# Edge tiles gathered four at a time and visited again at block borders: a graph attention layer on one core

## The chip, the cores and the metric

The kernel runs on one core of one Trainium2 chip. The metric is device time in microseconds (us) of one launch. In the text PE is TensorE, DVE is VectorE, ACT is ScalarE, POOL is GpSimd and SP is SyncE.

## The reference

For 6,250 nodes of 256 features and 100,000 edges, sorted by destination:

```
xn   = layernorm(x)
h    = xn @ W                              # 8 heads of 32
e    = leaky_relu(a_src[src] + a_dst[dst], 0.2)
p    = exp(e - max over the edges into dst)
gnn  = segment_sum(p / denom[dst] * h[src], dst) + bias
mix  = linear attention of xn, feature map elu + 1, 8 heads
x1   = x + gnn + mix
out  = x1 + ffn(layernorm(x1))             # two of 8 experts, picked once for all nodes
```

The destinations are drawn as `dst = int(6250 * u**2)` with u uniform, then sorted, so low-numbered nodes have many more edges than high-numbered ones.

## The kernel before

**Tiles and steps.** Nodes lie in 49 blocks of 128, edges in 784 tiles of 128 (`ET`, the last ones padded). A step takes one edge tile and one block of destinations. A tile with edges on both sides of a block border is taken twice, so there are 784 + 48 = 832 steps (`STEPS`). Steps go in quads of four, and four quads make a body: 208 quads, 52 bodies (`BODIES`).

**A quad.** POOL gathers four tiles of 264 numbers for each edge from the table in HBM with one indirect DMA a step (`gathers`, L596), also where the step takes the same tile again; it goes on into a place of the 16-tile ring `gath` when the quad that used it is summed. ACT makes two sets of one-hot matrices: `away[1]` and `oh` (edge by destination, L707 and L717), `away[0]` and `oht` (destination by edge, L714 and L720). PE picks the destination's scores with `oht` (`spread_ad`, L966: float32, 16 columns). DVE makes the scores (`score_and_add`: L1333, L1336, L1339), ACT their exponentials (`p_of`: L725, L727, L728), DVE multiplies the gathered rows in place (`weigh`, L1311). PE sums the rows by destination (`sum_up`, L976: four products, each in a PSUM bank of its own), and DVE adds the four banks, one after the other, to the block of `acc` that each step belongs to (L1321).

**What lies between the quads.** The linear attention runs in the same loop as hooks: in bodies 0 to 25 keys and values (`kv_h0`, L985 and L987; `kv_h2`, L997 and L1002; on DVE `kv_h1` and L1355), then once `m_stage` (L1361 to L1370 on DVE), and from body 26 on queries (`att_h0` L1034, `att_h1` L1042, `att_h2` L1051, `att_h3` L1060 and L1062 on PE; L1376, L1382, L1383, L1389, L1395 on DVE), one pair of node blocks a body for 24 pairs and a last block.

**Ahead of the loop.** `x` is normalized, turned and projected; ACT writes the table rows (L668), SP stores them in 13 pieces (`store_table`, L427) between the stores of `xn`. The last piece stands behind the store of `dst_rows` (L435) on SP. A count of borders by comparisons gives each step its tile; POOL then gathers the rows of `dst_pad` and `src_pad` (7 + 7 indirect DMAs, L551), DVE casts and shifts them (L1257 to L1263), PE turns them (`turn_rows`, L906). The first gather of the loop waits for the last piece of the table (`stored`).

**Behind the loop**, from L1471 on, come the division, the second normalization, the choice of experts and the experts' products. The change doesn't touch them.

All orders are written out by hand; each engine waits on counting semaphores. At the head of each body PE and DVE load 16 registers with the blocks of its 16 steps (`blocks_of`).

## Time and profile before

| | us |
|---|---|
| median of 3 runs | 1575.73 |
| lowest and highest of them | 1570.1, 1580.62 |
| the profiled execution, its own time | 1574.23 |
| its span (first to last instruction) | 1572.4 |

The profile is of that one execution; starts are counted from its first instruction. The mean granted clock of TensorE over the span is 0.904 of full speed.

### The profile page before, as it was taken

Reading aid. Unit: us, or ns where it says so; the run is one execution under the profiler, and the core shown is the slowest. Engines: PE = TensorE matmul, PEld = TensorE weight load, DVE = VectorE, ACT = ScalarE, POOL = GpSimd, SP = SyncE. Lnnn points to the kernel's source line nnn. Section 1 sums busy time; section 2 is a strip of 40 time slices with the busy share of each in tenths; the row PEclk is TensorE's granted clock in tenths of the full one; section 3 lists DMA queues with packets and bytes.
Section 4 is the critical chain, followed back from the end, with each engine's and each line's share of the span. In section 5 each row is a group of like instructions: output and inputs, shape, how many; then the busy total and the mean of one; then the engine's idle time right before and its main releaser. Section 6 shows DMA issues by size and latency. Waiting matters only on the chain.

```text
span 1572.4 us, 29242 instructions
## 1 busy us (share of the span) xinstructions
PE 1414.5 (90%) x6481; PEld 1082.3 (69%) x6482; DVE 977.1 (62%) x2574; ACT 998.8 (64%) x2754; POOL 977.8 (62%) x1095
## 2 busy tenths in 40 slices
PE   8868898989889998888999999999967999999998
PEld 6646776777777776677877777777733567566665
DVE  7546766667666766677768677677788424333242
ACT  3677877778777877688778778778737221211211
POOL 4757777777777777677777777777757323323231
PEclk9978999889898988899789789788889999999999
DMA  9845555555555555455555555555510200000000
GB/s 273 292 136 142 150 147 145 146 146 149 147 146 147 149 144 143 110 147 149 141 143 150 135 145 147 141 144 146 141 39 1 71 17 20 20 17 23 13 23 19
DMA packets 118173, 184.93 MB, mean 118 GB/s; under 512 B 23034, under 2 KB 91262, under 8 KB 118110
## 3 DMA queue, kind: packets, MB, share of 16 engines
q0 software_dynamic: 40384, 113.43, 27.7%
q1 hardware_dynamic: 47806, 43.86, 8.9%
q10 hardware_dynamic: 29952, 27.28, 7.5%
q8 instruction: 13, 0.21, 0.1%
q14 instruction: 18, 0.15, 0.0%
HBM read 164.81 MB, written 20.48 MB: 118 GB/s over the span
## 4 chain that ended last, share of the span: by engine, by line
PE 69%; DMA 11%; DVE 10%; issue 5%; POOL 4%; DVEq 1%; ACT 0%; SPq 0%; POOLq 0%
PE bank L976 23%; PE bank L1155 11%; PE bank L1165 11%; DMA work<-table,idx 10%; PE bank L966 8%; PE bank L997 4%; PE bank L1062 4%; DVE acc L1321 3%; PE bank L1034 3%; PE bank L987 2%; POOL work L596 1%; PE bank L1002 1%; DVE work L1458 1%; POOL work L551 1%; DVE acc L1451 1%
## 5 line engine op out<-in xcount | busy, mean ns | idle before, releaser
L596 POOL DMA_INDIRECT work<-table,idx x832 | 786.4, 945 | 279.0 <-issue 267.2
L976 PE MATMUL bank<-work 128*128 128x264 f32 x1664 | 499.5, 448 | 102.7 <-DVE acc L1321 97.3
L976 PEld LDWEIGHTS bank<-work 128*128 128x128 f32 x1664 | 311.4, 209 | 234.7 <-issue 109.8
L1321 DVE TENSOR_TENSOR acc<-acc,bank 128x264 f32 x832 | 356.9, 429 | 42.1 <-PE bank L976 0.9
L707 ACT ACTIVATE work<-iota_f,dl 128x128 f32<-128x128 f32 x832 | 263.4, 389 | 1.1 <-issue 1.1
L966 PEld LDWEIGHTS bank<-aa,work 128*128 128x128 f32 x1664 | 249.4, 215 | 20.9 <-issue 2.1
L1311 DVE TENSOR_TENSOR work<-work,bank 128x1024 f32<-128x1024 f32 x208 | 251.0, 1207 | 2.3 <-ACT bank L727 2.3
L855 ACT ACTIVATE work<-bank,work 128x512 f32<-128x512 f32 (+1 forms) x104 | 68.8, 661 | 268.4 <-PE bank L1155 268.0
L966 PE MATMUL bank<-aa,work 128*128 x1664 | 225.8, 269 | 0.8 <-ACT work L720 0.8
L1333 DVE TENSOR_TENSOR work<-work,bank 128x32 f32<-128x32 f32 x208 | 38.9, 187 | 231.0 <-PE bank L966 136.7
L725 ACT ACTIVATE work<-work 128x32 f32<-128x32 f32 x208 | 47.3, 227 | 212.0 <-DVE work L1339 211.6
L1155 PE MATMUL bank<-xT,work 128*128 (+1 forms) x416 | 172.0, 572 | 0.7 <-DVE work L1528 0.7
L1165 PE MATMUL bank<-work 128*128 128x256 f32 (+1 forms) x784 | 171.9, 378 | 0.0
L1165 PEld LDWEIGHTS bank<-work 128*128 128x128 f32 (+1 forms) x784 | 147.8, 189 | 26.9 <-issue 5.7
L714 ACT ACTIVATE work<-work,place 128x512 f32<-128x512 bf16 x208 | 149.2, 717 | 0.0
L717 ACT ACTIVATE work<-work,ones 128x512 f32<-128x512 f32 x208 | 147.0, 707 | 0.7 <-PEq L951 0.7
L720 ACT ACTIVATE work<-work,ones 128x512 f32<-128x512 f32 x208 | 146.9, 706 | 0.0
L640 POOL TENSOR_TENSOR work<-work,half 128x1 f32<-128x1 f32 x49 | 35.3, 721 | 172.9 <-DVE work L1556 169.2
L1155 PEld LDWEIGHTS bank<-xT,work 128*128 128x128 f32 x416 | 77.2, 192 | 88.4 <-issue 87.7
L1549 DVE TENSOR_TENSOR work<-bank,work 128x256 f32<-128x256 f32 x49 | 20.8, 425 | 163.7 <-PE bank L1165 163.2
L634 POOL TENSOR_TENSOR work<-work 128x256 f32<-128x256 f32 x49 | 35.7, 729 | 78.9 <-DVE work L1541 78.9
L1062 PE MATMUL bank<-m_sb,work 128*128 128x256 f32 x196 | 66.7, 479 | 0.0
(215 smaller groups left out, 1544.9 us busy)
## 6 DMA issues: line engine op xcount, KB each, us to landing
work<-dst_rows ACTq DMA_DIRECT2D x208, 128.0 KB, 3.4
work<-table,idx POOLq DMA_INDIRECT x832, 3.0
table<-work SPq DMA_DIRECT2D x12, 528.0 KB, 5.7
xn_d<-acc SPq DMA_DIRECT2D x6, 1024.0 KB, 7.4
work<-xn_d SPq DMA_DIRECT2D x24, 256.0 KB, 3.3
work<-in_x_dram SPq DMA_DIRECT2D x24, 256.0 KB
out_dram<-work SPq DMA_DIRECT2D x48, 128.0 KB, 1.7
acc<-in_x_dram SPq DMA_DIRECT2D x4, 1024.0 KB, 12.1
```

The source lines that it names most:

```text
L596: pool.indirect_dma_start(out=gath[:, j, :], out_offset=None, in_=table[:, :], in_offset=bass.IndirectOffsetOnAxis(ap=idx[:, j:j + 1], axi ...
L707: last = act.activation(away[1][:, t, :], iota_f[:], ACT.Abs, bias=dl[:, bass.ds(QUAD * q + t, 1)], scale=-1.0)
L714: act.activation(away[0], dlr[:, QUAD * (j % 4):QUAD * (j % 4) + QUAD, :], ACT.Abs, bias=place[:], scale=-1.0).then_inc(dlr_used, 1)
L717: act.activation(oh[j % 4], away[1], ACT.Relu, bias=ones[:, 0:1], scale=-1.0).then_inc(oh_made, 1)
L720: act.activation(oht[j % 2], away[0], ACT.Relu, bias=ones[:, 0:1], scale=-1.0).then_inc(oht_made, 1)
L966: last = pe.matmul(bank[2 if j % 2 == 0 else 7][:, o:o + 16], oht[j % 2][:, t, :], aa[:, 8:][:, bass.ds(b[t], 16)], start=True, stop=True)
L976: last = pe.matmul(bank[SUMS[t]][:, 0:ROW], oh[j % 4][:, t, :], gath[:, 4 * (j % 4) + t, :], start=True, stop=True)
L1062: last = pe.matmul(o, qn[:, m * 2 * P + t * P:m * 2 * P + t * P + P], m_sb[:, m, :], start=False, stop=(m == C - 1))
L1155: last = pe.matmul(bank[k % 4][:, 0:n], w1s[:, e, c, j * P:j * P + P], xTv[:, c, bass.ds(4 * P * g, n)], start=(c == 0), stop=(c == C - 1))
L1165: last = pe.matmul(bank[4 + t][0:min(P, n - t * P), 0:D], hT[:, k, t * P:min(t * P + P, n)], w2s[:, k, :], start=(k == 0), stop=(k == EJ - 1))
L1311: dve.tensor_mul(h, h, p_bank(j).unsqueeze(3).broadcast_to([P, QUAD, HEADS, FH])).then_inc(weighed, 1)
L1321: dve.tensor_add(sums, sums, bank[SUMS[t]][:, 0:ROW]).then_inc(added[t], 1)
```

## The change

A lot is four edge tiles. It is gathered once, and a step now takes one lot and one block of destinations: a lot with a border in it is taken again for the next block from where it lies. There are 196 lots (`NQ`) and 196 + 48 = 244 steps (`STEPS`), 61 bodies of four steps.

- POOL (`gathers`): 784 indirect DMAs in place of 832, into a ring of four lots; a lot's place is free when its last step is weighed. SP tells this on with `lot_free`, and `arrived` when a lot has landed (`lots`). The sources come to `idx` by DMA from SP (`stage`), 16 tiles at a time, in place of ACT's copies (L733).
- PE: the four products of a step are summed in one bank (two banks take turns). The picked scores are three bfloat16 parts that are added up (`parts`, 48 columns, one bfloat16 pass in place of float32). The sum of the keys is a column of ones on `xg` (257 columns), and L1002 goes. Four register loads a body, not 16.
- DVE: one `add` a step, not four. `weigh` writes to a buffer of its own, `wgt`. New are `whole_ad` (a reduction of the three parts, 192 numbers from PSUM to 64) and `one_hot_of_dst` (512 numbers, bfloat16 in and out), which takes the place of ACT's L714 and L720; `kv_h2`'s add goes. Twelve registers a body come from one joint table.
- ACT: L714, L720 and L733 go; it issues the loads of `xg` and `xr` that SP issued.
- Hooks of the queries lie in three of four bodies.
- Ahead of the loop: sources are loaded straight (no indirect gather), cast by POOL and turned after pair 20 of the projection (`turn_srcs`); destinations are 8 indirect DMAs, turned once the projection is done. SP issues the first two loads of `idx` and the store of `dst_rows` ahead of the last two pieces of the table. DVE makes more tables (`tables_of_steps`) and splits the scores in three parts.

The core of the diff:

```diff
-STEPS = ET + NT - 1
-BODIES = STEPS // BODY
+NQ = ET // QUAD
+STEPS = NQ + NB
+BODIES = STEPS // 4
...
+            def stage(g, h):
+                sp.dma_start(idx[:, BODY * h:BODY * h + BODY], srci[:, bass.ds(BODY * g, BODY)]).then_inc(idx_in[h], 16)
+
             for g in range(6):
                 store_xn(g)
                 store_table(2 * g)
+                if g == 5:
+                    sp.wait_ge(srci_made, 1)
+                    stage(0, 0)
+                    stage(1, 1)
+                    sp.wait_ge(dlb_made, 1)
+                    sp.dma_start(dst_rows.rearrange("(c p) e -> p c e", p=P), dlb).then_inc(dst_rows_out, 16)
                 store_table(2 * g + 1)
+            store_table(QUADS)
             store_xn(6)
-            sp.wait_ge(dlb_made, 1)
-            sp.dma_start(dst_rows.rearrange("(c p) e -> p c e", p=P), dlb).then_inc(dst_rows_out, 16)
-            store_table(QUADS)
...
+            def lots(g, h, more=True):
+                last = steps_of_lots(4 * g - 4, 4)
+                for j in range(4):
+                    sp.wait_ge(weighed, last[j])
+                    sp.sem_inc(lot_free, 1)
+                    sp.wait_ge(got[(j + 2) % 4], QUAD * 16 * g + (QUAD * 16 if j >= 2 else 0))
+                    sp.sem_inc(arrived, 1)
+                    if j == 1 and more:
+                        stage(g + 1, 1 - h)
...
+            def gathers(g, h, lots=range(4)):
+                for j in lots:
+                    pool.wait_ge(idx_in[h], 16 * (g // 2) + 16 if isinstance(g, int) else 16 * g[1] + 16)
+                    if g != 0:
+                        pool.wait_ge(lot_free, 4 * (g if isinstance(g, int) else g[0]) + j - 3)
+                    settle(pool)
+                    for t in range(QUAD):
+                        pool.indirect_dma_start(out=gath[:, QUAD * j + t, :], out_offset=None, in_=table[:, :],
+                                                in_offset=bass.IndirectOffsetOnAxis(ap=idx[:, BODY * h + QUAD * j + t:BODY * h + QUAD * j + t + 1], axis=0)).then_inc(got[j], 16)
...
-                    last = pe.matmul(bank[2 if j % 2 == 0 else 7][:, o:o + 16], oht[j % 2][:, t, :], aa[:, 8:][:, bass.ds(b[t], 16)], start=True, stop=True)
+                    last = pe.matmul(bank[4][:, 48 * t:48 * t + 48], oht[j % 2][:, t, :], parts[:, bass.ds(b, 48)], start=True, stop=True)
...
-                    pe.wait_ge(added[t], q + 4 if t < QUAD - 1 else q + 5)
-                    last = pe.matmul(bank[SUMS[t]][:, 0:ROW], oh[j % 4][:, t, :], gath[:, 4 * (j % 4) + t, :], start=True, stop=True)
+                    last = pe.matmul(bank[SUMS[j % 2]][:, 0:ROW], oh[j % 4][:, t, :], wgt[j % 2][:, t, :], start=(t == 0), stop=(t == QUAD - 1))
...
+            def one_hot_of_dst(q, j, u):
+                dve.wait_ge(dlr_in[j % 4], 16 * u + 16)
+                if after(q, 2):
+                    dve.wait_ge(ad_made, q - 1)
+                dve.tensor_scalar(oht[j % 2], dlr[:, QUAD * (j % 4):QUAD * (j % 4) + QUAD, :], place[:], None, ALU.is_equal).then_inc(oht_made, 1)
+
+            def whole_ad(q, j):
+                dve.wait_ge(ad_made, q + 1)
+                of = bank[4][:, 0:QUAD * 48].rearrange("p (t s k) -> p t k s", t=QUAD, s=3)
+                dve.tensor_reduce(ads_bank(j), of, AX_X, ALU.add).then_inc(ads_made, 1)
...
+            def body(i, hooks):
+                places = places_of(4 * i + 2, 4)
                 for j in range(4):
                     q = 4 * i + j
+                    b, at, lots_in = places[j]
+                    add(q, j, b)
+                    if there(q + 2):
+                        score(q + 2, j + 2, at, lots_in)
+                    if there(q + 3):
+                        whole_ad(q + 3, j + 3)
+                    if there(q + 5):
+                        one_hot_of_dst(q + 5, j + 1, i + (j + 5) // 4)
                     if j in hooks:
                         hooks[j]()
+                    if there(q + 2):
+                        weigh(q + 2, j + 2, at)
```

PE's body is `sum_up(q + 1)`, `spread_ad(q + 4)`, hook; ACT's is `one_hot_far(q + 4)`, `p_of(q + 2)`, `one_hots(q + 4)`, `load_dlr(q + 8)`, hook. `score` waits for `arrived` and for its own small results, `weigh` for `p_made` and for the sum of two steps before (`summed`).

## Rows read from the trace of the kernel before

**Rows 1.** The page: busy time of each engine; shares of the chain that ended last
```profile
PE 1414.5 (90%) x6481; PEld 1082.3 (69%) x6482; DVE 977.1 (62%) x2574; ACT 998.8 (64%) x2754; POOL 977.8 (62%) x1095
...
PE 69%; DMA 11%; DVE 10%; issue 5%; POOL 4%; DVEq 1%; ACT 0%; SPq 0%; POOLq 0%
```
**Rows 2.** The gather's line: count, ns min/median/max, first and last start
```profile
L596 POOL DMA_INDIRECT work<-table,idx x832: 940/946/977, 90.5 to 1150.4; - x167
```
**Rows 3.** Timeline of POOL: start, us, what, idle before; a plain gather, the longest pause
```profile
640.49 0.94 POOL L596 DMA_INDIRECT work<-table,idx  x1 [5.64 <-issue]
...
1132.95 0.95 POOL L596 DMA_INDIRECT work<-table,idx  x1 [0.30 <-issue]
```
**Rows 4.** Timeline of ACT behind the attention's one-time stage
```profile
636.40 0.23 ACT L725 ACTIVATE work<-work 128x32 f32<-128x32 f32 x1 [8.98 <-DVE work L1339]
```
**Rows 5.** Timeline of PE, bodies of the second half, pieces at full clock
```profile
1033.80 0.63 PE L1051 MATMUL bank<-ident,work 128*128 128x128 f32 x4
...
1037.72 1.06 PE L1042 MATMUL bank<-kb,work 128*128 128x8 f32 x8
...
1050.02 1.97 PE L1034 MATMUL bank<-xT,wqs 128*128 x8
...
1143.98 0.27 PE L1060 MATMUL bank<-bsum_parts,part_ones 65*128 65x256 bf16 x1
...
1144.95 0.27 PE L1060 MATMUL bank<-bsum_parts,part_ones 65*128 65x256 bf16 x1
...
1145.93 1.94 PE L976 MATMUL bank<-work 128*128 128x264 f32 x8
...
1147.71 0.96 PE L966 MATMUL bank<-aa,work 128*128 x8
```
**Rows 6.** DVE: one add (page), one score and weighing, one attention piece (timeline)
```profile
L1321 DVE TENSOR_TENSOR acc<-acc,bank 128x264 f32 x832 | 356.9, 429 | 42.1 <-PE bank L976 0.9
...
1036.19 0.68 DVE L1389 TENSOR_TENSOR work<-work,bank 128x512 f32<-128x512 f32 x1
...
1150.25 0.18 DVE L1333 TENSOR_TENSOR work<-work,bank 128x32 f32<-128x32 f32 x1
...
1151.41 1.22 DVE L1311 TENSOR_TENSOR work<-work,bank 128x1024 f32<-128x1024 f32 x1 [0.53 <-ACT bank L727]
```
**Rows 7.** DVE by shape, ahead of the loop: nearest kin of the two new operations
```profile
L1273 DVE TENSOR_REDUCE work<-aa 128x8 f32<-128x392 f32 x1 | 1.1, 1114 | 2.3 <-POOL aa L547 2.3
...
L1263 DVE CAST work<-work 128x896 bf16<-128x896 f32 x1 | 0.6, 626 | 0.0
...
L1277 DVE TENSOR_REDUCE work<-bank 16x1 f32<-16x128 f32 x1 | 0.3, 278 | 0.5 <-PE bank L941 0.5
```
**Rows 8.** The page: one of ACT's pieces that go, in every quad
```profile
L720 ACT ACTIVATE work<-work,ones 128x512 f32<-128x512 f32 x208 | 146.9, 706 | 0.0
```
**Rows 9.** Second half of the loop: us, busy of each engine, PE's clock, DMA
```profile
640.00:1150.00 510.00, 474.65 (x2343) 392.46 (x2344) 375.56 (x927) 412.49 (x1222) 377.00 (x399) 0.87 0.55 142
```
**Rows 10.** Timeline of the end of the set-up: turning, last table piece, first gather
```profile
76.38 1.76 PE L906 MATMUL bank<-ident,work 128*128 128x128 f32 x7 [6.92 <-DVE work L1259]
...
86.81 0.61 SPq L427 DMA_DIRECT2D table<-work  x1
...
90.46 0.97 POOL L596 DMA_INDIRECT work<-table,idx  x1 [4.51 <-DMA table<-work]
```
**Rows 11.** Timeline of POOL and DVE at 49 and 58 us: gathers beside normalizing
```profile
49.09 3.62 POOL L551 DMA_INDIRECT work<-dst_pad,work  x1 [0.18 <-issue]
...
49.18 2.66 DVE L1202 TENSOR_SCALAR acc<-acc,work 128x256 f32<-128x256 f32 x8
...
58.20 2.76 DVE L1202 TENSOR_SCALAR acc<-acc,work 128x256 f32<-128x256 f32 x8 [2.85 <-POOL work L516]
...
58.54 1.04 POOL L551 DMA_INDIRECT work<-dst_pad,work  x1 [0.18 <-issue]
```
**Rows 12.** Timeline: the last instruction of the loop on DVE
```profile
1162.42 0.42 DVE L1397 TENSOR_TENSOR xT<-bank,work 128x256 f32<-128x256 f32 x1
```

More of the change, by code:

```diff
@@ L364, in blocks_of, with places_of, steps_of_lots, after @@
                 skip_runtime_bounds_check_because="a block is the sum of NB comparisons, times width")[1]
+        def places_of(k, n):
+            v = nc.values_load_multi_w_load_instructions(
+                of_step[0:1, bass.ds(3 * k, 3 * n)], engines=[mybir.EngineType.DVE], min_val=0, max_val=NB * ROW,
+                skip_runtime_bounds_check_because="a block's place, a lot's place and a lot's number plus one")[1]
+            return [(v[3 * t], v[3 * t + 1], v[3 * t + 2] & 255) for t in range(n)]
+        def steps_of_lots(k, n):
+            v = nc.values_load_multi_w_load_instructions(
+                lot_out[0:1, bass.ds(k, n)], engines=[mybir.EngineType.SP], min_val=0, max_val=1024,
+                skip_runtime_bounds_check_because="a lot's number and that of the borders up to it, plus one")[1]
+            return [x & 255 for x in v]
+        def after(k, n):
+            return not isinstance(k, int) or k >= n
+        def there(k):
+            return not isinstance(k, int) or k < STEPS
         def p_bank(j):
             return bank[2 if j % 2 == 0 else 7][:, P_AT:P_AT + QUAD * HEADS].rearrange("p (t k) -> p t k", t=QUAD)
+        def ads_bank(j):
+            return bank[2 if j % 2 == 0 else 7][:, ADS_AT:ADS_AT + QUAD * 16].rearrange("p (t k) -> p t k", t=QUAD)
         def rows_of(t, i, n=1):
@@ L462, in _ @@
+            sp.wait_ge(src_padded, 32)
+            for j in range(2):
+                sp.wait_ge(got[j], QUAD * 16)
+                sp.sem_inc(arrived, 1)
+            with sp.Fori(0, NG16 // 2 - 1) as u:
+                lots(2 * u + 1, 1)
+                lots(2 * u + 2, 0)
+            lots(NG16 - 2, 1)
+            lots(NG16 - 1, 0, more=False)
+            for j in range(2, 4):
+                sp.wait_ge(got[j], QUAD * 16 * NG16)
+                sp.sem_inc(arrived, 1)
             picks = []
@@ L760, in att_h1, with body @@
                          rq[:, 0:w * HEADS].unsqueeze(2).broadcast_to([P, w * HEADS, FH])).then_inc(rqx_made, 1)
-            def body(i, early, late, left=2):
+            def body(i, early, late):
                 for j in range(4):
@@ L1303, in _ @@
-            dve.sem_inc(ksum_added, 2)
+            then(dve.scalar_tensor_tensor(out=aav[:, :, 16:24], in0=sm, scalar=SLOPE, in1=sm, op0=ALU.mult, op1=ALU.max))
+            left = aav[:, :, 8:24]
+            for k in range(3):
+                cast = dve.tensor_copy(partv[:, :, 16 * k:16 * k + 16], left)
+                if k < 2:
+                    then(cast)
+                    then(dve.tensor_sub(left, left, partv[:, :, 16 * k:16 * k + 16]))
+            cast.then_inc(shift_ready, 1)
+            dve.wait_ge(zeroed, 7)
```

518 lines of the change are left out of this document (266 added, 252 removed).

## Prediction

> **What bounds the kernel now.** I read the page's busy shares first, then the chain, then the gather's own line and POOL's timeline. The shares name PE (90%), and so does the chain (69%) [rows 1]. Neither settles it. POOL shows 62%, but its gathers run from 90.5 to 1150.4 us [rows 2], and a plain one is 0.95 us with 0.30 us of issue ahead of it, 1.25 us from start to start [rows 3]. 831 such intervals are 1039 us of the 1060 us between first and last gather. Only 21 us are left for all pauses, the longest 5.64 us [rows 3]. So the loop's length is POOL's queue, whatever the busy share says. PE is close behind: 474.65 us busy of 510 in the second half, at a granted clock of 0.87, between 1.2 and 2.4 GHz [rows 9]. The loop ends at 1162.8 us [rows 12]; what follows is not touched.
>
> **Gathers.** 48 fewer at 1.25 us: 60 us off the queue. The limit, if POOL stays the bound, is 784 x 1.25 = 980 us.
>
> **The start.** The first gather begins at 90.46, released by the last table piece, issued at 86.81 [rows 10]. PE had stood 6.92 us waiting for DVE's cast of the gathered rows, with pairs still to project [rows 10]. In the new order the turning of the sources needs no gather, and that of the destinations comes behind the last projection, so PE's 6.9 us go and one of the two turnings (1.76 at its longest) leaves the path; one stays inside it. I take 7.5 us: first gather at 83. Against it, SP now waits for `srci_made` and `dlb_made` and issues three DMAs ahead of the last two pieces; the destination gathers run from 49 us on, some by 58 [rows 11], so I estimate `dlb` near 73, ahead of the last projections. If that cover fails, the 7.5 us are lost (bounds 0 and 9). The three-part split is five DVE instructions more on the way to the first `spread_ad`; the new first scores move from 99 us by less than the gathers do, and the queue has four lots of room.
>
> **How many steps meet how many lots.** With dst = 6250 u^2, edges below node n are 100,000 sqrt(n/6250), so border b lies at lot 27.95 sqrt(b) and step 27.95 sqrt(b) + b. The keys' part is 104 steps: sqrt(b) = 3.33, 93 lots. The queries' part is 140 steps on 103 lots. A lot costs POOL 5.0 us, so a step is worth 5.0/1.12 = 4.5 us there in the first part, and 5.0/1.36 = 3.7 us in the second, from 4.0 at its start down to 3.4. Here lies the point: the compute engines keep their cost for a step, and there are 36 steps more.
>
> **PE per step.** `sum_up` stays: eight float32 matmuls, 1.78 us to the next piece at full clock [rows 5]. Its pauses for the four adds go. `spread_ad` was 0.96 us [rows 5]. It becomes four bfloat16 matmuls of 48 columns. Nearest rows: half of the eight float32 ones is 0.48; the 256-column bfloat16 one is 0.27, by columns 0.05 each, 0.2 for four. I take 0.4, nearer to the row of the same narrow product. Hooks of a queries' body: 1.97 + 1.06 + 0.63 + twice 0.97 (from 1143.98 to 1144.95) = 5.6 us [rows 5]. A hooked body is 4 x 2.18 + 5.6 = 14.3 us at full clock, 16.5 us at 0.87; an unhooked one 8.7 to 10.
>
> **DVE per step.** One add of 0.43 in place of four; a score of 0.63 (1150.25 to the 0.53 us wait ahead of 1151.41); `weigh` 1.21 to 1.22 [rows 6]. `whole_ad` reduces 192 numbers from PSUM: bounds 0.28 (the reduction of 128 from PSUM) and 0.55 (1.11 us for 392 with a stride) [rows 7]; I take 0.35, nearer to the PSUM row. `one_hot_of_dst` has 512 numbers: the cast of 896 is 0.63, by length 0.36; bounds 0.2 and 0.6 [rows 7]. Sum 3.0, with gaps 3.1 us; an unhooked body with its register loads 12.8 us. Queries' hooks add 3 x 0.68 + 0.42 = 2.5 us [rows 6]: 15.3 us a hooked body. The 0.53 us wait for ACT is now covered by the two new operations; if ACT is late it costs up to 0.5 a step.
>
> The row of L1263, a cast that writes bfloat16, shows 0.70 ns a number. The Trainium skill (VectorE: DVE Perf Modes, "The perf-mode tier table") lets a bfloat16 SBUF `tensor_scalar` run four numbers a cycle; an estimate from that page for 512 numbers is 0.3 us, which would take 0.06 us off a step.
>
> **ACT per step.** 412 us for 100 quads is 4.1 us; L720 and the equally long L714 (0.71 each) go [rows 8, 9]: 2.7 us, below DVE. Behind its new waits for landed `xg` and `xr` places (it issues those loads) stand only its own next one-hots, made four steps ahead.
>
> **SP.** `lots` chains `lot_free` and `arrived` in one order. A free place is told only after the next lot but one has landed or the next is weighed; with 15 us of gathers between, I cost it at nothing. Without that cover it is one landing, about 3 us, a lot.
>
> **The sum.** First gather 83; 93 lots x 5.0 = 465; 8 us from landing to the weighed step: 556. PE at 12 to 13 us of work and DVE at 13 us in a body that POOL makes 18 long: all hidden there. The one-time stage keeps scores away for 9 us [rows 4]; before, POOL lost 5.64 of it [rows 3], now the compute engines lose 10: 566. The queries' part: of 35 bodies 25.5 have hooks. There PE (14.3 to 16.5) and DVE (15.3) are level and hand over to each other each step, so I take 16.8; 25.5 x 16.8 + 9.5 x 12.8 = 428 + 122 = 550 us, against 103 x 5.0 = 515 for POOL. The loop ends at 1116, 47 us earlier; 1574.2 - 47 = 1527. The profiled execution is 1.5 us under the median of the runs shown, so I give 1528. From here POOL is no longer what the loop waits for in its second half.
>
> **Rival 1: POOL stays the bound to the end.** It speaks for it that a hooked body at PE's full clock is 14.3 us, and that the four bodies together may average under 515/35 = 14.7 us. Then the last gather is at 83 + 980 + 10 us of pauses = 1073, the end 15 us behind: 1088, 75 us off, 1498. Against it: the clock was 0.87 here with PE 93% busy [rows 9].
>
> **Rival 2: compute steps cost their upper bounds.** `whole_ad` 0.55, `one_hot` 0.6, and twelve register loads on DVE that aren't hidden: DVE 14.5 us unhooked, 17 hooked, 18 with handovers: 25.5 x 18 + 9.5 x 14.5 = 597. The loop ends at 1163: no change, 1575.
>
> **Rival 3, slower: DVE and POOL shut each other out.** A gather at 49.09 took 3.62 us, 2.68 longer than a plain one, exactly beside eight DVE operations from SBUF to SBUF lasting 2.66 us, 0.33 for each [rows 11]. `one_hot_of_dst` is the first of this kind in the loop, 244 times. At 0.33 each the queue gets 81 us longer: 1061 us, as before. DVE in turn waits behind a running gather: half of 0.94 in 76% of cases, 0.36 us a step. Then the keys' part ends at 83 + 465 + 34 + 8 + 10 = 600, and the queries' part takes 25.5 x 17.8 + 9.5 x 14.2 = 589: 1189, 26 us later, 1601. It decides from 0.28 us of queue for each one-hot (68 us gained / 244), alone with POOL. Against it: an equal run of eight at 58.20 left the gather at 58.54 at 1.04 us, 0.1 more [rows 11]; the 3.62 is the first indirect DMA of the kernel, and may be that. The row first, then the rule: the Trainium skill (SBUF — State Buffer, "Who interferes with whom") says a two-port DVE operation and GpSimd's descriptor writing exclude each other, whoever starts first. By that rule this rival holds; the second run of rows 11 disagrees, the first agrees.
>
> **Rival 4: the sources staged ahead bring nothing**, as `dlb_made` comes late and the last table pieces queue behind it: 7.5 us of the gain go, 1536.
>
> **How the numbers follow.** A run-to-run spread of 10 us among three makes 1% (16 us) about what a measurement can tell from no change. Forecast 0.50 (own range 1510 to 1555); rival 1 0.17; rival 2 0.17; rival 3 0.10; rival 4 0.06. Faster by over 1% is under 1560: forecast, rivals 1 and 4 nearly whole: 0.70. Within 1%: rival 2 and the tail of the forecast: 0.19. Slower: rival 3 and a little of rival 2: 0.11. The range runs from 1500, most of rival 1, to 1580, rival 2 whole.
>
> **What would show it.** Gathers 1.25 us apart with pauses under 1% up to about 565 us, then pauses that add up to 30 us or more, released by SP or DVE; first gather at 83; L966's successor near 0.4 us a step; `whole_ad` near 0.35 and one-hots near 0.36; PE's clock 0.85 to 0.9 in both halves. Gathers longer than 0.95 us or one-hots of 0.6 to 1.3 us would show rival 3; a gather queue without pauses to the end rival 1. Wrong altogether I would be if PE's clock fell to its lower level for long stretches, as its work per us shrinks in the first part: at 1.2 GHz throughout, the 14.3 us of a hooked body would be up to 28.6.

## The result, and the profile after

The changed kernel takes 1504.28 us (median of 4 runs, 1501.45 to 1511.21) beside 1574.74 us (4 runs) for the kernel before: ratio 0.9548, 95% interval 0.9516 to 0.958, 70 us faster. The forecast of 1528 us was 24 us too high. The outer range of 1500 to 1580 held the time; the forecast's own range, 1510 to 1555, to which half of the chances went, did not, and rival 1's 1498 lay nearer. The profiled execution took 1504.04 us with a span of 1501.9 us.

Four rows show where the time came from. They answer to [rows 2], [rows 10] and [rows 12]: the gather's line in the source view (count, ns min/median/max, first and last start), its pauses by releaser, the first gather, and the last add of the loop.

```profile
L656 POOL DMA_INDIRECT work<-table,idx x784: 940/946/1316, 83.0 to 1078.4; - x196
...
L656 POOL DMA_INDIRECT work<-table,idx x784 | 743.0, 948 | 256.5 <-issue 228.6 <-SPq L503 24.4 <-DMA table<-work 3.1
...
83.02 1.04 POOL L656 DMA_INDIRECT work<-table,idx  x1 [3.14 <-DMA table<-work]
...
1091.82 0.43 DVE L1438 TENSOR_TENSOR acc<-acc,bank 128x264 f32 x1 [2.07 <-PE bank L1062]
```

The loop ends at 1092.25 us, 70.6 us before the 1162.8 of [rows 12]. The account: 48 gathers fewer at 1.25 us are 60.0; the first gather starts 7.4 us earlier; 783 intervals of 1.25 us are 978.8 of the 995.4 us between first and last gather, so the pauses are 16.6 us where they were 21, 4.6 less (with the rounding of 1.25), and some 15 of them come after 570 us; and the last gather is followed by 13.9 us of loop, 1.5 more than before. 60.0 + 7.4 + 4.6 - 1.5 = 70.5. What follows the loop is as long as it was. The 7.4 us are those of one profile on each side: among the runs below with an unchanged set-up the first gather starts between 79.7 and 83.0 us.

The page of the changed kernel, as [rows 1]: PE fell from 90% of the span to 83%, DVE kept its share, and the chain now changes engines.

```profile
PE 1247.2 (83%) x5888; PEld 927.3 (62%) x5889; DVE 953.5 (63%) x2599; ACT 829.5 (55%) x2419; POOL 928.9 (62%) x1043
...
PE 38%; issue 17%; DVE 14%; POOL 12%; DMA 9%; ACT 4%; DVEq 4%; ACTq 1%; SPq 1%; POOLq 0%
```

The two parts of the loop differ: the keys' part, up to body 25, and the queries' part from body 26 on. Below are the windows 80:540 and 540:1080 (us, busy us of PE, weight loads, DVE, ACT, POOL, granted clock, DMA share, GB/s), to be held against [rows 9]. In the first PE has 337 us of work in 460; in the second 449 in 540, at a clock of 0.96 where the second half had 0.87 before.

```profile
80.00:540.00 460.00, 337.28 (x1625) 255.80 (x1625) 291.71 (x744) 283.30 (x881) 346.13 (x365) 0.88 0.60 152
540.00:1080.00 540.00, 449.41 (x2483) 362.11 (x2482) 428.47 (x1129) 394.00 (x1266) 396.89 (x420) 0.96 0.61 152
```

The waits of the same kernel (engine, line, releaser, us, times, longest), for 100:540 and 575:1080: in the keys' part DVE's score waits for landed lots (SP's `arrived`); in the queries' part that wait is no longer among the long ones. There DVE's first add of a body waits for "issue", which I read as its own queue at work.

```profile
DVE work L1420 <- SPq L505: 77.8, 56, 2.7
```
```profile
DVE acc L1438 <- issue: 42.2, 27, 2.1
DVE acc L1438 <- PE bank L1062: 21.1, 13, 2.5
```

What DVE's queue does there is in the chain from 599.97 us on: 1.46 us in L388, the load of twelve registers, and 1.32 us of issue behind it. The timeline of DVE shows the same hole from outside: weighing ends at 601.68, the add begins 1.57 us later.

```profile
600.22 1.46 DVEq L388
601.68 1.32 issue
```
```profile
600.47 1.21 DVE L1431 TENSOR_TENSOR work<-work,bank 128x1024 f32<-128x1024 f32 x1
603.25 0.43 DVE L1438 TENSOR_TENSOR acc<-acc,bank 128x264 f32 x1 [1.57 <-issue]
```

The prices of the new operations (lines of DVE in the page; PE's two from the lines of 80:1095 and the timeline):

```profile
L1410 DVE TENSOR_SCALAR work<-work,place 128x512 bf16<-128x512 bf16 x244 | 92.7, 380 | 0.2 <-issue 0.2
L1415 DVE TENSOR_REDUCE bank<-bank 128x64 f32<-128x192 f32 x244 | 87.5, 359 | 1.8 <-PE bank L1052 1.8
```
```profile
593.47 0.26 PE L1052 MATMUL bank<-parts,work 128*128 x4
...
795.71 3.34 PE L1062 MATMUL bank<-work 128*128 128x264 f32 x8 [0.27 <-DVE work L1431]
...
801.28 1.94 PE L1062 MATMUL bank<-work 128*128 128x264 f32 x8
```

Bodies and steps are read by the starts of weighing; four of them are one body. The keys' part takes 17.9 us a body on average, the one-time stage puts one step of 10.6 us into it, and body 26 begins at 575.6 us. From there a hooked body (one with a piece of the queries in it) is 14.8 us where nothing disturbs it (steps of 3.9, 2.9, 3.5, 4.5), which I call a plain one; an unhooked one is 14.8 on average too (2.7, 2.7, 2.7, 6.6). The long fourth step belongs to the loop's back-edge, the jump from its end to its start: the last unhooked body, behind which the loop is left, takes 13.0 us with a fourth step of 4.7. The 24 full hooked bodies average 15.2, since four of them take 16.7 to 18.3.

### The profile page after: what moved, and what is told of

Its sections match the earlier page's. It is cut to its first block, busy times and chain, and to the rows that moved or that the text cites. A ratio compares the mean times of both kernels' runs of the same rounds, so it can differ in the third digit from the quotient of the medians.

```text
span 1501.9 us, 27819 instructions
## 1 busy us (share of the span) xinstructions
PE 1247.2 (83%) x5888; PEld 927.3 (62%) x5889; DVE 953.5 (63%) x2599; ACT 829.5 (55%) x2419; POOL 928.9 (62%) x1043
## 4 chain that ended last, share of the span: by engine, by line
PE 38%; issue 17%; DVE 14%; POOL 12%; DMA 9%; ACT 4%; DVEq 4%; ACTq 1%; SPq 1%; POOLq 0%
POOL work L656 11%; PE bank L1254 11%; PE bank L1244 11%; DMA work<-table,idx 9%; PE bank L1062 8%; DVE work L1431 4%; DVEq L388 3%; PE bank L967 2%; ACT work L765 2%; PE bank L1144 1%; DVE acc L1438 1%; DVE work L1410 1%; DVE work L1567 1%; DVE work L1422 1%; DVE acc L1560 1%
## 5 line engine op out<-in xcount | busy, mean ns | idle before, releaser
L1062 PEld LDWEIGHTS bank<-work 128*128 128x128 f32 x1952 | 387.4, 205 | 201.6 <-issue 126.6
L765 ACT ACTIVATE work<-iota_f,dl 128x128 f32<-128x128 f32 x976 | 312.0, 391 | 53.4 <-issue 19.0
L1431 DVE TENSOR_TENSOR work<-work,bank 128x1024 f32<-128x1024 f32 x244 | 297.4, 1219 | 25.6 <-ACT bank L781 17.6
L1438 DVE TENSOR_TENSOR acc<-acc,bank 128x264 f32 x244 | 103.7, 425 | 140.1 <-issue 100.5
L773 ACT ACTIVATE work<-work,ones 128x512 f32<-128x512 f32 x244 | 172.5, 707 | 0.1
L1052 PEld LDWEIGHTS bank<-parts,work 128*128 128x128 bf16 x976 | 58.4, 100 | 140.5 <-issue 113.2
L1052 PE MATMUL bank<-parts,work 128*128 x976 | 66.7, 188 | 80.9 <-DVE bank L1415 75.5
L1410 DVE TENSOR_SCALAR work<-work,place 128x512 bf16<-128x512 bf16 x244 | 92.7, 380 | 0.2 <-issue 0.2
L1415 DVE TENSOR_REDUCE bank<-bank 128x64 f32<-128x192 f32 x244 | 87.5, 359 | 1.8 <-PE bank L1052 1.8
L1084 PE MATMUL bank<-work 128*128 128x257 f32 (+1 forms) x196 | 55.2, 429 | 0.1
## 6 DMA issues: line engine op xcount, KB each, us to landing
table<-work SPq DMA_DIRECT2D x12, 528.0 KB, 4.8
```

Source lines behind the costliest of these rows:

```text
L765: last = act.activation(away[1][:, t, :], iota_f[:], ACT.Abs, bias=dl[:, bass.ds(QUAD * q + t, 1)], scale=-1.0)
L773: act.activation(oh[j % 4], away[1], ACT.Relu, bias=ones[:, 0:1], scale=-1.0).then_inc(oh_made, 1)
L1052: last = pe.matmul(bank[4][:, 48 * t:48 * t + 48], oht[j % 2][:, t, :], parts[:, bass.ds(b, 48)], start=True, stop=True)
L1062: last = pe.matmul(bank[SUMS[j % 2]][:, 0:ROW], oh[j % 4][:, t, :], wgt[j % 2][:, t, :], start=(t == 0), stop=(t == QUAD - 1))
L1410: dve.tensor_scalar(oht[j % 2], dlr[:, QUAD * (j % 4):QUAD * (j % 4) + QUAD, :], place[:], None, ALU.is_equal).then_inc(oht_made, 1)
L1415: dve.tensor_reduce(ads_bank(j), of, AX_X, ALU.add).then_inc(ads_made, 1)
```

## The experiments

Twelve kernels ran. Each has its ratio to the kernel before, from runs on the same chip; the differences in us to the changed kernel are those of the ratios times 1575, each uncertain by some 6 to 9 us. Where bodies or parts of the loop are compared, it is between one profiled execution of each.

**1. More gathers.**

```
                     for t in range(QUAD):
                         pool.indirect_dma_start(... gath ...)
+                    if j == 0:
+                        if g != 0:
+                            pool.wait_ge(spare_in, 16 * g[0])
+                            settle(pool)
+                        pool.indirect_dma_start(out=spare[:], ... idx[:, BODY * h:BODY * h + 1] ...).then_inc(spare_in, 16)
```

> The changed kernel with one more row gather in front of the second tile row of every group of sixteen: 49 more, into a spare place that nobody reads, so nothing is left out. Theory A (the gather queue paces the whole loop): 49 x 1.25 = 61 us more on the queue, of which the 17 us of pauses that the changed kernel has may swallow a part: 45 to 61 us slower, 1550 to 1565 us. Theory B (the forecast: the queue paces the keys' part, the compute engines the queries' part): 29 us in the keys' part, and some 20 in the queries' part where the queue is 7 us behind the engines: about 50 us slower. Theory C (what the change brought is relief of PE and DVE, one sum and one add for four tiles, not the 48 gathers): under 10 us slower, 1505 to 1515 us.

1548.59 us, ratio 0.9824 (0.9788 to 0.9859): 43 us slower, so theory C is out. The sum is just under the 45 of A and the 50 of B and doesn't part them. The place of the loss tells more: body 26 begins at 605.8 instead of 575.6, 30.2 us later for 24 extra gathers, each with its full 1.25 us. The queries' part, from there to the last weighing, takes 528.0 us instead of 512.6: 25 more gathers, 31 us of queue, cost 15.4. The first part is the queue's; in the second it had some 16 us to spare.

**2. Three gathers a lot.**

```
-                    sp.wait_ge(got[(j + 2) % 4], QUAD * 16 * g + (QUAD * 16 if j >= 2 else 0))
+                    sp.wait_ge(got[(j + 2) % 4], 48 * g + (64 if j >= 2 else 16))
... (the same count once more, behind the loop)
-                    for t in range(QUAD):
+                    for t in range(QUAD if g == 0 else QUAD - 1):
```

> The changed kernel with three gathers instead of four for each lot past the first four lots: the fourth tile of a lot keeps the rows that an earlier gather left there, which is the part of the computation that is left out. The queue falls by 192 x 1.25 = 240 us, to 740 us, and is no bound anywhere; what remains is the own pace of the compute engines. Theory A (the queue paced the queries' part too): a body there falls from 14.8 us to 12.8 to 13.8 us, and the keys' part to some 13.5 us a body: the loop ends near 910 us, 1320 us in all. Theory B (forecast: the engines pace the queries' part): a body there stays at 14.5 to 15 us, only the keys' part gets shorter: the loop ends near 970 us, 1380 us in all. PE's busy share then is over 90% in both parts; a fall of its granted clock below 0.9 would add 5 to 10%.

1422.95 us, ratio 0.9028 (0.8992 to 0.9064), 82 us faster. This is the run that decides. Body 26 begins at 488.9 us, 87 us earlier; the queries' part takes 513.4 us, against 512.6 with all gathers. A quarter of the gathers of that part was gone, and not a microsecond with it: hooked bodies 14.8 us, with the same four steps. The window of the queries' part shows the same engines as above, POOL apart.

```profile
489.00:1000.00 511.00, 428.60 (x2375) 347.01 (x2373) 406.54 (x1076) 377.46 (x1209) 276.75 (x293) 0.96 0.50 125
```

B holds for the queries' part. PE is busy 84% of it, not the 90% that I expected. In the keys' part the engines' own pace is 14.5 us a body, where I expected 13.5; this is 26 us of the 43 by which the run was slower than B's 1380.

**3 and 4. One more DVE operation a step: from SBUF, or from PSUM.**

```
+                dve.tensor_scalar(twice[:, j % 2], dlr[...], place[:], None, ALU.is_equal)
                 dve.tensor_scalar(oht[j % 2], dlr[...], place[:], None, ALU.is_equal).then_inc(oht_made, 1)
```
```
+                dve.tensor_reduce(twice[:], of, AX_X, ALU.add)
                 dve.tensor_reduce(ads_bank(j), of, AX_X, ALU.add).then_inc(ads_made, 1)
```

> The changed kernel with the comparison that makes the bfloat16 one-hot of the destinations done twice on DVE, the first into a spare buffer: 244 more DVE operations from SBUF to SBUF of 0.36 us, nothing left out. Without a lock between DVE and POOL: the same as with the doubled reduction (its sister run), gathers stay at 0.95 us, keys' part unchanged, queries' part 140 x 0.36 = 50 us at most longer; 10 to 50 us slower. With a lock (rival 3 of the prediction, 0.33 us of queue for each): 80 us more on the queue, keys' part 34 us later, in all 80 us slower or more, and at least 40 us slower than the sister run.

> The changed kernel with the reduction that puts the three parts of the scores together done twice on DVE, the first into a spare buffer: 244 more DVE operations from PSUM of 0.36 us, nothing left out. Theory A (the queue paces to the end, DVE has slack): under 25 us slower, since a body of 14.8 us would go to at most 14.3 to 15.5. Theory B (the engines pace the queries' part, DVE among them): 0.36 x 140 = 50 us in the queries' part, none in the keys' part: 40 to 50 us slower. If PE alone paces there: under 15 us.

1548.13 us (ratio 0.9799, 0.9757 to 0.9842) and 1544.88 us (0.9795, 0.9761 to 0.9829): the two are the same. The gather's line of the first has 488 one-hots beside it:

```profile
L657 POOL DMA_INDIRECT work<-table,idx x784: 940/946/1307, 81.4 to 1121.5; - x196
...
L657 POOL DMA_INDIRECT work<-table,idx x784 | 745.9, 951 | 298.3 <-issue 238.0 <-SPq L504 57.2 <-DMA table<-work 3.1
```

Median 946 ns as ever, 2.9 us more in all: nothing like the 80 us of a lock of rival 3's size. (A small one there is; see the rivals below.) Body 26 starts at 578.4 and 577.2, within 3 us of the changed kernel; the whole loss is in the queries' part, 554.1 and 549.1 us instead of 512.6. 0.36 us a step on DVE cost 0.26 to 0.30 us a step there, unevenly: the steps at the loop's back-edge went from 6.5 to 8.9 us (six of them), about half of the hooked bodies to 15.3 on average, the others to 17. DVE is on the path of that part, and has room in the first.

**5. One more product a step on PE.**

```
-                for t in range(QUAD):
+                for t in [0, 1, 2, 3] * 2:
                     last = pe.matmul(bank[4][:, 48 * t:48 * t + 48], oht[j % 2][:, t, :], ...)
```

> The changed kernel with the four bfloat16 matmuls of a step that spread the destinations' scores done twice on PE, with the same result: 0.3 us of PE more a step, nothing left out. Doubled DVE work of 0.36 us a step had cost 37 to 41 us in the queries' part. Theory A (PE paces the queries' part, as it did before the change; its busy share is 83%): 140 x 0.3 = 42 us slower, as much as the same time on DVE. Theory B (the path there runs from score over ScalarE's exponentials and weighing to the sum, and the spreading lies beside it): under 15 us slower. In the keys' part nothing in either case. If the clock falls with more PE work, 5 us more at most.

1509.46 us, ratio 0.9579 (0.955 to 0.9609), 5 us more than the changed kernel, inside the uncertainty. The queries' part takes 517.5 us. PE's spreading lies beside the path. Its sums in eight matmuls were not tried in this way.

**6. The kernel before, with 51 gathers less.**

```
-                for j in [QUAD * k + t for k in quads for t in range(QUAD)]:
+                for j in [QUAD * k + t for k in quads for t in range(QUAD)][:None if isinstance(i, int) else -1]:
... (DVE waits for that tile's first gather only)
```

> The kernel before, with the last of the sixteen gathers left out in each of its 51 looped bodies: that tile keeps older rows, which is the part of the computation that is left out. The queue is 51 x 1.25 = 64 us shorter. Theory A (the queue alone paced the kernel before; relief of the other engines adds nothing): 55 to 64 us faster, 1512 to 1522 us, as much as the whole change. Theory B (in the keys' part the queue paced it, in the queries' part PE was level with it, 93% busy at a granted clock of 0.87): some 27 bodies x 1.25 = 34 us faster in the keys' part and 0 to 15 in the queries' part: 1526 to 1542 us. Theory C (PE bound it, as its busy share of 90% says): under 10 us faster.

1514.47 us, ratio 0.96 (0.9579 to 0.9621): 63 us faster than the kernel before, all of the 64 of the queue. Theory A holds for the kernel before. Its 24 bodies from 26 on went from 20.4 to 19.1 us each, 31 us together, though PE had been called 93% busy there. The windows of both kernels (before, then with fewer gathers) show how:

```profile
864.00:868.00 4.00, 2.25 (x17) 1.88 (x15) 1.78 (x5) 4.00 (x11) 3.09 (x4) 1.00 0.59 149
868.00:872.00 4.00, 3.78 (x15) 2.88 (x15) 3.70 (x9) 3.47 (x11) 3.09 (x4) 0.71 0.44 113
872.00:876.00 4.00, 4.00 (x15) 3.61 (x16) 3.43 (x11) 2.53 (x9) 3.01 (x4) 0.50 0.56 150
876.00:880.00 4.00, 4.00 (x16) 3.47 (x15) 0.80 (x3) 2.15 (x6) 2.86 (x4) 0.50 0.51 134
...
896.00:900.00 4.00, 4.00 (x16) 3.07 (x16) 2.58 (x7) 3.69 (x12) 3.09 (x4) 0.62 0.54 147
900.00:904.00 4.00, 4.00 (x13) 3.16 (x14) 2.12 (x7) 2.84 (x9) 3.09 (x4) 0.53 0.48 126
...
640.00:1150.00 510.00, 474.65 (x2343) 392.46 (x2344) 375.56 (x927) 412.49 (x1222) 377.00 (x399) 0.87 0.55 142
```
```profile
620.00:1100.00 480.00, 450.60 (x2341) 365.55 (x2339) 376.28 (x931) 405.44 (x1207) 347.95 (x369) 0.92 0.55 143
```

At 867.44 DVE had stood 2.20 us for a gathered row, and PE 1.96 us behind it, as their timelines say:

```profile
867.44 0.19 DVE L1333 TENSOR_TENSOR work<-work,bank 128x32 f32<-128x32 f32 x1 [2.20 <-DMA work<-table,idx]
...
868.22 2.84 PE L976 MATMUL bank<-work 128*128 128x264 f32 x8 [1.96 <-DVE acc L1321]
```

Then the granted clock fell to 0.50, the 1.2 GHz level, from 870 to 883 us, with PE fully busy. At its quickest a body of this kernel takes 17.8 us, less than the queue's 20.0; it runs ahead and is stopped by the queue. Between 640 and 1150 us the trace has five such stretches of 14 us at the low level, each behind a pause of PE of 2.0 to 2.6 us. With fewer gathers none of the five is left, and the clock is 0.92. But these are only about half of the 133 us at the low level. Most of the other 13 stretches, shorter ones, follow no such pause: in the 10 us ahead of the one at 897 us, in the windows above, PE never stood longer than 0.6 us. Bodies of 20.6 us go with them, and they are found in the kernel with fewer gathers too. So a part of PE's 93% was slow work that followed a stop by the queue; what brings on the rest is open.

**7. The sources staged last, as before.**

```
             for g in range(6):
                 store_xn(g); store_table(2 * g)
-                if g == 5: <wait srci_made, stage(0, 0), stage(1, 1), wait dlb_made, store dst_rows>
                 store_table(2 * g + 1)
             store_table(QUADS)
+            <the same five>
```

> The changed kernel with the staging of the first sources and the store of the destination rows moved behind the last store of the table: this part of the change undone. Mine: staging needs 2.3 us from issue to landing, about what the table's last piece needs too, and both are issued within 1 us: the first gather starts 1 to 3 us later than at 83.0, the first one-hots of the destinations 4 us later, the whole 1 to 4 us slower. Rival: staging ahead is worth the 7.5 us by which the first gather moved: first gather near 90, 7 us slower. Other rival: the other order lets the table's last stores start earlier, by the wait for the cast of the destinations and three issues, and the first gather comes before 83: 0 to 3 us faster.

1508.84 us, ratio 0.9561 (0.9534 to 0.9588), the same within what is measured. The first gather started at the same time, with another releaser:

```profile
83.01 1.04 POOL L655 DMA_INDIRECT work<-table,idx  x1 [3.34 <-DMA idx<-srci]
```

Staging ahead brings nothing, and costs nothing: the two landings it exchanges are level.

**8. The destination rows turned among the projections.**

```
                 if r == 20:
                     turn_srcs()
-            turn_rows()
+                if r == 22:
+                    turn_rows()
```

> The changed kernel with PE's turning of the gathered destination rows put back among the last projections (ahead of the last two pairs), as the kernel before had it: this part of the change undone. Mine: PE stands for DVE's cast of the rows with projections behind it, the last piece of the table is late by 5 to 7 us, and the first gather moves from 81 to 83 us to 87 to 90; as the queue paces the keys' part, the whole is slower by the same 5 to 7 us, 1509 to 1512 us. Rival (the start gained by other things, such as fewer set-up operations on DVE): first gather within 1.5 us of the changed kernel's.

1511.49 us, ratio 0.9587 (0.9544 to 0.9629): 6 us slower, with an interval that reaches to nothing. The first gather started at 85.79; among the runs with an unchanged set-up it was between 79.7 and 83.0. But my reason was wrong. PE did not wait:

```profile
75.80 0.38 PE L959 MATMUL bank<-ident,acc 128*128 128x128 f32 x2
76.01 1.04 PE L995 MATMUL bank<-ident,work 128*128 128x128 f32 x8
76.89 2.92 PE L967 MATMUL bank<-wg,xT 128*128 128x272 f32 x12
...
85.79 1.04 POOL L656 DMA_INDIRECT work<-table,idx  x1 [5.31 <-DMA table<-work]
```

The cast was there in time. Only the destinations' rows, half as many, are now gathered; from this I read that most of the 6.92 us of [rows 10] went with the sources' gathers, but no run tried that alone. The place of the turning is worth its own 1.04 us on PE, and 2.8 us at the first gather if one profile of each may be compared. Body 26 starts 3.0 us later; the rest of the profiled execution's loss lies in the queries' part, which the turning doesn't touch.

**9. The register load in four pieces.**

```
-                places = places_of(4 * i + 2, 4)
                 for j in range(4):
                     q = 4 * i + j
-                    b, at, lots_in = places[j]
+                    b, at, lots_in = places_of(q + 2, 1)[0]
```

> The changed kernel with DVE's one load of twelve registers a body split into four loads of three registers, each at the head of its step. Nothing left out. Now the load takes 2.7 us in one piece at the head of a body, of which weighing hides 1.2 us. Theory A (the load is on the path of the queries' part, 1.3 to 1.5 us a body): three registers in 0.7 us are hidden behind weighing, the engines' pace there goes from 14.8 to about 13.5 us a body, but the gather queue, with 17 us of pauses in all, lets only that much through: 10 to 16 us faster, 1488 to 1494 us, pauses of the queue gone. Theory B (ScalarE's queue paces, whatever DVE does at the head of a body): within 3 us of the changed kernel. Theory C (a load costs a fixed time each, above 1 us): four loads cost more than one, 10 to 40 us slower in the queries' part.

1492.32 us, ratio 0.946 (0.9436 to 0.9483): 14 us faster than the changed kernel, as theory A said. The step at the head of a body fell from 4.5 to 2.8 us, the one behind it rose from 3.9 to 4.8, so a plain hooked body went from 14.8 to 14.0, and the queries' part from 512.6 to 499.2 us (in the profiled execution, which at 1485.44 us was the quickest of the five and 7 us under their median). The chain from 600 to 640 us of this kernel is the queue again, and the gather's line has 11 us of idle less than the changed kernel's:

```profile
by line: POOL work L656 55.0%; issue 29.6%; DMA work<-table,idx 18.5%; POOLq L653 0.4%; POOLq L668 0.2%; POOLq L378 0.1%
```
```profile
L656 POOL DMA_INDIRECT work<-table,idx x784 | 743.5, 948 | 245.4 <-issue 226.5 <-SPq L503 15.4 <-DMA table<-work 3.2
```

**10. ScalarE's exponentials first.**

```
+                    if there(q + 2):
+                        p_of(q + 2, j + 2)
                     if there(q + 4):
                         one_hot_far(q + 4)
-                    if there(q + 2):
-                        p_of(q + 2, j + 2)
```

> The changed kernel with ScalarE's order in a step turned: the exponentials of step q + 2 come ahead of the four one-hot differences (1.3 us) of step q + 4, not behind them. Nothing left out. Theory A (ScalarE's queue is a link of the path in the queries' part: a chain there runs through the four differences and the exponentials to weighing): 0.3 us or more a step less until the gather queue paces: 6 to 12 us faster, 1492 to 1498 us. Theory B (DVE's own queue paces, 12.5 us of work and 1.6 us of bare register load in a hooked body of 14.8; ScalarE has 2 us to spare): within 5 us of the changed kernel.

1529.62 us, ratio 0.97 (0.9657 to 0.9744): 24 us slower, which neither theory had. All of it is in the queries' part, 537.4 us instead of 512.6. The steps tell where: 16 of the 24 hooked bodies take over 16 us, against 4 in the changed kernel. In 15 of them the third step is 5.0 us or longer instead of 3.5. In the six that come behind the back-edge the first step is 5.4 us instead of 4.0 too. Windows of one such body, and then its sum in eight matmuls, which takes 1.94 us at full clock:

```profile
802.00:806.00 4.00, 2.88 (x21) 2.18 (x19) 3.65 (x9) 3.94 (x14) 2.84 (x3) 1.00 0.45 105
806.00:810.00 4.00, 3.47 (x15) 2.94 (x16) 3.90 (x11) 3.62 (x13) 3.06 (x4) 0.78 0.75 216
810.00:814.00 4.00, 4.00 (x20) 3.14 (x20) 2.13 (x8) 3.23 (x11) 3.08 (x4) 0.79 0.55 152
...
578.00:1100.00 522.00, 437.44 (x2329) 350.60 (x2327) 397.62 (x1051) 375.78 (x1186) 367.32 (x388) 0.92 0.58 147
```
```profile
807.59 3.23 PE L1062 MATMUL bank<-work 128*128 128x264 f32 x8 [0.27 <-DVE work L1431]
```

One dip of the clock is worth some 1.6 us a body; 11 more long third steps are 18 of the 25 us, if all come by the clock. The six first steps are another 8, and shorter unhooked bodies give 5 back. A third step of 4.9 us beside one of 3.4 marks about half of the hooked bodies of experiments 3 and 4 too, so a part of what DVE's extra work cost may have come by PE's clock. Why the clock dips in one order of ScalarE and not in the other was not tried.

**11. Three gathers and the load in four pieces**: the edits of 2 and 9 together.

> Three gathers for each lot past the first four (every fourth tile keeps older rows: this is left out) together with the register load in four pieces: the own pace of the engines once more, to see what the bare load costs where the queue hides nothing. With three gathers alone: 1423 us, 14.8 us a hooked body, 14.1 us a body of the keys' part. Theory A (the load's bare part, 1.3 to 1.6 us, comes off every body): 60 bodies x 1.4 = 84 us faster, 1339 us; hooked bodies 13.3 us. Theory B (another path of ScalarE or PE, 13.3 us of work in a hooked body, is close behind): hooked bodies 14.0 to 14.5, 30 to 60 us faster.

1364.23 us, ratio 0.8667 (0.8626 to 0.8708): 57 us faster than with three gathers alone, as B said, not the 84 of A. A plain hooked body is 14.0 us; the 24 average 14.0 instead of 15.3, without one over 16 us. The keys' part fell from 14.5 to 13.5 us a body. The unhooked bodies rose from 14.7 to 15.6: at the loop's back-edge the step is 7.0 us. The engines' own queries' part is thus 484 us with the split load, below the queue's 499.

**12. A version meant to be better**: the edits of 9 and 10, and the last two gathers, of padding alone, left out by writing the last two groups of sixteen out after the loop.

> A version meant to be better: the register load in four pieces, ScalarE's exponentials ahead of the differences, and the last two gathers, of padding alone, left out (nothing that counts is left out). The load in pieces alone gave 1492 us with 3.6 us of pauses left in the queue. What can still go is these pauses and 2.5 us of gathers: 1486 to 1492 us, 0 to 6 us faster than with the load in pieces alone; if the queue paces to the end no order of the other engines gives more.

1495.4 us, ratio 0.9494 (0.9458 to 0.9529), above the 1486 to 1492 expected and no better than experiment 9 (0.946); the intervals overlap. ScalarE's new order did no large harm here, but the queue's idle time (253.5 us for 782 gathers) was 8 us above that of experiment 9. Experiment 9 is the best kernel of this study.

## Why the forecast was right, and where it missed

**What bounded the kernel before.** Right: the queue, not PE. Experiment 6 gives the full price of 1.25 us for each gather taken away. But the forecast also called PE "close behind" from its 93% at a clock of 0.87, and that took slow work for its need: at its quickest, at full clock, a body took 17.8 us where the queue takes 20.0.

**Gathers and start.** 60 us and 7.5 us were foretold; 60.0 and 7.4 were measured, the former confirmed by experiments 1 and 6. That the second agrees to 0.1 us is luck, as the start moves by 3 us between profiles. Its reason was at most half right: PE's wait stayed away also with the turning back among the projections (experiment 8), so the new place of the turning is not what removed it, and staging ahead had no part in it (experiment 7). Gathering half as many rows is the cause left, not shown. Rival 4 priced that staging at 7.5 us; it was worth nothing, and its loss would have cost nothing.

**The keys' part.** Queue-bound as forecast (experiments 1 to 4). Its end was put at 566 us, the one-time stage included; body 26 begins at 575.6, 9.6 us later. The stage's step was 10.6 us, 7.8 more than a plain step of 2.8, against the 10 forecast. The rest I read from the counts, and no run tried it: the score of step 106 comes with this body, one or two lots beyond the 93 counted, and 13.9 rather than 8 us lie between a gather and its weighed step at the loop's end.

**The queries' part: the step that failed.** The forecast was that the engines pace it, not the queue, and experiment 2 shows that. The term that was mis-sized is the hooked body: "I take 16.8", from PE at 14.3 to 16.5 and handovers. It measured 14.8 for a plain one, 15.2 on average: 1.6 x 25.5 = 41 us too much. Two sizes stand behind it. First, PE's clock: 0.87 was taken over from the kernel before, where about half of the low clock followed stops by the queue (experiment 6); it became 0.96, and why the other half shrank too is not shown. At that clock more of PE's spreading costs next to nothing (experiment 5). Where the clock falls it still costs: in experiment 10, near the forecast's case by chance, the hooked bodies took 16.4 us on average and the whole 1530. Second, handovers cost little: DVE, with 12.5 us of work and 1.6 us of bare register load, paces a plain body of 14.8 us (experiments 3, 4 and 9), with another path close behind at 14.0 (experiment 11). On the other side the unhooked bodies took 14.8 instead of 12.8, 14 us in the seven of the loop, by the pause at the loop's back-edge, for which the forecast had no term; the one without it took 13.0. Together with smaller terms 550 became 517 us. 9.6 later at its start and 33 shorter: 1116 + 9.6 - 33 = 1093 for the loop's end, 1092.25 measured.

**The queue's own limit** there, 515 us in the forecast, was too high as well: it enters the part with four lots gathered ahead. Experiment 9, queue-bound again, took 499; experiment 1, less its 31 us, gives 497. So the margin between the two bounds was 13 to 16 us, where the forecast had 35.

**The signs.** Of those named, the even gathers up to 565 us held. PE's clock of 0.85 to 0.9 held in the first part (0.88) and missed in the second (0.96). The pauses of 30 us or more behind 565 us missed: they were 15 us, 16.6 in all, nearer to the 10 us of rival 1. By this sign alone the two could not be told apart; experiment 2 does it.

**Prices.** `spread_ad` 0.26 to 0.37 (forecast 0.4), `whole_ad` 0.36 (0.35), the one-hot 0.38 on average (0.36), with a median of 0.345. The estimate by the Trainium skill (VectorE: DVE Perf Modes, "The perf-mode tier table") was 0.3 us; the measured median of 345 ns lies between that and the row.

**The rivals.** Rival 1, the queue to the end, gave 1498, nearer than the forecast, but by chance: its last gather (1073) and the measured one (1078) lie close because the two bounds are so close, and experiment 2 rules its mechanism out. Rival 2 fell with the prices. Rival 3 fell by its size: 0.28 us of queue per one-hot was its threshold, and the 244 one-hots that experiment 3 adds lengthened the gathers by 2.9 us, 0.012 each.

Its mechanism is there, though. The Trainium skill (SBUF — State Buffer, "Who interferes with whom") states the exclusion of two-port DVE operations and GpSimd's descriptor writing, and the trace agrees. The one-hots, from SBUF to SBUF, take from 342 to 590 ns; the reductions from PSUM, of the same length, never more than 366.

```profile
L1410 DVE TENSOR_SCALAR work<-work,place x244: 342/345/590, 92.8 to 1077.7; 128x512 bf16<-128x512 bf16 x122
```
```profile
L1415 DVE TENSOR_REDUCE bank<-bank x244: 354/360/366, 95.2 to 1084.7; 128x64 f32<-128x192 f32 x122
```
```profile
872.04 0.35 DVE L1410 TENSOR_SCALAR work<-work,place 128x512 bf16<-128x512 bf16 x1
...
872.16 1.04 POOL L656 DMA_INDIRECT work<-table,idx  x1 [0.30 <-issue]
...
1010.40 0.95 POOL L656 DMA_INDIRECT work<-table,idx  x1 [0.30 <-issue]
...
1010.89 0.57 DVE L1410 TENSOR_SCALAR work<-work,place 128x512 bf16<-128x512 bf16 x1
```

All 64 one-hots that started 0.47 to 0.70 us behind the start of a gather ended 1.06 to 1.08 us behind it, as if held until one point in the gather; those that started 0.1 to 0.4 us behind it kept their 345 ns. The other way round, all 11 gathers that started 0.09 to 0.18 us behind the start of a one-hot took 0.98 to 1.07 us. Both are short and rare: 8.5 us of DVE in the whole loop, 0.035 us a step where the rival had 0.36, and under 2 us of queue. In the set-up gathers are held beside longer DVE operations, two casts and L1386, which has both inputs in SBUF:

```profile
87.89 0.57 DVE L1386 TENSOR_TENSOR work<-work,aa 128x392 f32<-128x392 f32 x1 [1.20 <-issue]
88.11 1.17 POOL L656 DMA_INDIRECT work<-table,idx  x1 [0.30 <-issue]
...
90.72 0.57 DVE L1390 CAST parts<-aa 128x784 bf16<-128x784 f32 x1
90.84 1.26 POOL L656 DMA_INDIRECT work<-table,idx  x1 [0.30 <-issue]
...
92.34 0.57 DVE L1390 CAST parts<-aa 128x784 bf16<-128x784 f32 x1
92.40 1.32 POOL L656 DMA_INDIRECT work<-table,idx  x1 [0.30 <-issue]
```

Gathers of 0.95 us became 1.17 to 1.32 where they started inside such an operation.

## What to carry to other kernels

Read a granted clock together with who paused before it: in a stretch that another engine's queue paces, a part of the low clock can be a result of that pace (here about half), and the clock of that stretch is no safe price for the kernel once the queue is relieved. Where two bounds are level, take gathers, or whatever the queue holds, away in a kernel of their own, and see which part of the loop does not move; a busy share, here 93% of PE and 62% of POOL, says neither. Look for bare register loads at the head of a body on the engine that paces: split by step, most of their time hid behind the instruction in front of them. And where an operation has a median of 0.345 us and a mean of 0.38, look at what the long ones ran beside.

## What the runs showed of the hardware that was not expected

- Loading twelve registers on DVE and using them keeps its queue for 2.8 us (1.46 in the load, 1.32 behind it), of which only the instruction already running hides a part; cut into loads of three, the step at the head of a body was 1.7 us shorter (4.5 to 2.8) and a plain body 0.8 us (14.8 to 14.0).
- Five pauses of PE of 2.0 to 2.6 us in the kernel before were each followed by 14 us at the 1.2 GHz level with PE busy; shorter stretches at that level came without such a pause. In the changed kernel the same eight matmuls took 3.3 us in a dip of the clock and 1.94 at full clock.
- A bfloat16 one-hot on DVE that starts 0.47 to 0.70 us into a gather of POOL takes up to 0.59 us instead of 0.345; a gather that starts 0.09 to 0.18 us into a one-hot takes up to 1.07 us instead of 0.95.
- The order of two groups of instructions on ScalarE, with no work added, went with a fall of PE's clock in the queries' part from 0.96 to 0.92 and cost 24 us.
- At the back-edge of a loop of four unrolled bodies ScalarE stood 3.37 us for "issue":

```profile
648.76 1.28 ACT L765 ACTIVATE work<-iota_f,dl 128x128 f32<-128x128 f32 x4 [3.37 <-issue]
```
